# Rows, weight pairs and MLP weights move in smaller transfers spread over the steps; first and last norms in halves; softmax sums inverted per sequence

### What does this kernel compute?

```python
x = x + _layernorm(_L0_attn_ref(_layernorm(x), W_Q, W_K, W_V, W_O, b_Q, b_K, b_V, b_O))
x = x + _layernorm(_L0_ffn_ref(_layernorm(x), gate_W_packed, gate_scales, ...))
# attention
q, k, v = (einsum('bpd,hde->bphe', x, W) + b for W, b in ...)
scores = einsum('bqhe,bkhe->bhqk', q, k) / sqrt(128)
attn = softmax(where(causal, scores, -100000.0))
z = einsum('bkhe,bhqk->bqhe', v, attn)
out = einsum('bqhe,hed->bqd', z, W_O) + b_O
# MLP
gate, up = xt @ Wg.T, xt @ Wu.T          # Wg, Wu, Wd dequantised from 4 bits
out = (gelu_tanh(gate) * up) @ Wd.T
```

### What was edited?

- Start: x of chunk 0 comes in four transfers of one tile; its statistics and the inverse roots are taken in halves, and each tile is normalised, transposed and signalled by itself, the first half through `ubank`. The first scores are now part of step 0, behind q and k of step 1, and the values come ahead of the transposed probabilities.
- `send_around` is cut in `send` and `fetch`; the weight pairs of the next step are issued between them. One pair of q and k swaps places with two of v.
- The x rows: `x_in` (at steps 3, 5), the store of x1 (11, 13) and `x_res` (15, and 1 of the next chunk) move in halves, where they moved whole at steps 14 and 10.
- A dequantised MLP piece has eight slots in a chunk instead of seven. The loads into `weights` are of two pieces, one a step, instead of six.
- `invert_sums` inverts two of four columns at a time, and POOL waits for each half.
- End: the last two gate and up products of the last chunk are issued one step earlier together; the last norm reads the banks directly, in halves, and the output is stored in halves.

```diff
-    def send_around(n):
+    def send(n):
         i = n % 2
         sp.wait_ge(s.turned, 2 * n + 2)
...
+    def fetch(n):
+        i = n % 2
         if n >= 2:
             sp.wait_ge(s.full, nth(("z", n - 2)))
         sp.wait_ge(s.sent, 16 * (n + 1))
...
-    sp.dma_start(mem.x_in[:], chunk(x_v, 0)).then_inc(s.x, 16)
+    for t in range(TT):
+        sp.dma_start(mem.x_in[:, t:t + 1], x_v[:, t:t + 1, :]).then_inc(s.first_x[t], 16)
...
     for n in range(STEPS_ALL):
         c, j = n // HEADS, n % HEADS
-        send_around(n)
+        send(n)
         for pair in pairs_of_step(n + 1):
             load_pair(pair)
+        fetch(n)
...
-        if c and j == 10:
-            finish(c)
-            if c == 1:
-                sp.wait_ge(s.stored, 16)
-        if j == 14 and 0 < c + 1 < NCH:
-            next_x(c + 1, chunk(x_v, c + 2) if c + 1 < NCH - 1 else chunk(x1_v, 0))
-        if c == NCH - 1:
-            for q in range(NT // 2):
-                if j == min((6 * q + 5) // 2, HEADS - 2) + 1:
-                    load_w4(q)
+        if j in (3, 5):
+            next_x(c, (j - 3) // 2)
+        elif c and j in (11, 13):
+            store_x1(c, (j - 11) // 2)
+        elif j == 15:
+            load_res(c, 0)
+            if c == NCH - 1:
+                load_res(c, 1)
+        elif c and j == 1:
+            load_res(c - 1, 1)
+        if c == NCH - 1 and j >= 2:
+            load_w4(j - 2)
+    for unit in range(HEADS - 2, PIECES // 2):
+        load_w4(unit)
...
-W4_SLOTS = [1, 3, 5, 7, 9, 11, 13]
+W4_SLOTS = [1, 3, 5, 7, 9, 11, 13, 15]
...
     def invert_sums(n, i):
-        dve.wait_ge(s.exp, 2 * n + 2)
-        dve.reciprocal(mem.rsum[i][:], mem.sums[i][:]).then_inc(s.rsum, 1)
+        for b in range(2):
+            dve.wait_ge(s.exp, 2 * n + b + 1)
+            dve.reciprocal(mem.rsum[i][:, 2 * b:2 * b + 2],
+                           mem.sums[i][:, 2 * b:2 * b + 2]).then_inc(s.rsum, 1)
...
     def normalise(n, i):
-        pool.wait_ge(s.rsum, n + 1)
         for b in range(2):
+            pool.wait_ge(s.rsum, 2 * n + b + 1)
...
-    for part in range(6):
-        finish_y(part, NCH)
+    for i in range(2):
+        dve.wait_ge(s.last_down, i + 1)
+        for t in (2 * i, 2 * i + 1):
+            last = dve.bn_stats(mem.stats[:, t, :], mem.obank[i][:, t % 2, :])
+        after(last)
+        half_moments(i)
+    dve.wait_ge(s.y_stored, NCH * 16)
+    dve.wait_ge(s.yres, NCH * 16)
+    for i in range(2):
+        dve.wait_ge(s.rstd, y_norm(NCH) + i)
+        for t in (2 * i, 2 * i + 1):
+            last = dve.tensor_scalar(y[:, t, :], mem.obank[i][:, t % 2, :], mem.mv[:, t, 0:1],
+                                     mem.rstd[:, t:t + 1], ALU.subtract, ALU.mult)
+        after(last)
+        t = 2 * i
+        dve.tensor_tensor(y[:, t:t + 2, :], y[:, t:t + 2, :], x_res[:, t:t + 2, :],
+                          ALU.add).then_inc(s.last_y, 1)
```

More of the change, by code:

```diff
@@ L41 @@
     PAIRS += [both("o", "o", h), both("q", "k", h + 4), both("q", "k", h + 5), both("o", "o", h + 2),
-              both("v", "v", h + 4), both("v", "v", h + 6), both("q", "k", h + 6),
+              both("q", "k", h + 6), both("v", "v", h + 4), both("v", "v", h + 6),
               both("q", "k", h + 7)]
@@ L54, in piece_of_step, with w4_place @@
     return None
+def w4_place(unit):
+    q, r = unit // 3, unit % 3
+    return 4 * q + 2 * r if r < 2 else 2 * NT + 2 * q
 def pairs_of_step(n):
@@ L99, in step_plan @@
                 ("z", n - 1), ("gu", 3), ("out", n - 1)]
+    values = [("v", t) for t in range(TT)]
+    if n == 0:
+        return [("q", 1), ("k", 1), ("scores", 0), *values, ("T", 0), ("scores", 1)]
     plan = [("q", n + 1), ("k", n + 1), ("T", n)]
@@ L108, in step_plan @@
         plan += [("z", n - 2)]
[L109 to L113, removed]
+    plan += [("pT", n - 1), ("scores", n + 1)]
+    return plan + values if n > 1 and n % HG == 1 else plan
 STEPS = [(n, kind, m) for n in range(STEPS_ALL + 1) for kind, m in step_plan(n)]
@@ L299, in __init__ @@
         self.w4_all = [sem(f"w4_loaded{q}") for q in range(NT // 2)]
+        self.first_x = [sem(f"first_x_loaded{t}") for t in range(TT)]
+        self.first_xn = sem("first_xn_ready")
+        self.first_xT = sem("first_half_xT_ready")
+        self.first_hi = sem("first_half_xT_hi")
         self.x = sem("x_loaded")
@@ L338, in __init__ @@
         self.down_used = sem("down_evacuated")
+        self.last_down = sem("last_down_ready")
+        self.last_y = sem("last_y_ready")
         self.y = sem("y_ready")
@@ L347, in x1_norm @@
 def x1_norm(c):
-    return 2 * c + 1
+    return 2 * c + 2
 def next_norm(c):
-    return 2 * c + 2
+    return 2 * c + 3
 def y_norm(c):
-    return 2 * NCH + 2 * c + (1 if c < NCH else 0)
+    return 2 * NCH + 2 * c + (2 if c < NCH else 1)
 def y_next_norm(c):
-    return 2 * NCH + 2 * c + 2
+    return 2 * NCH + 2 * c + 3
 def mlp_plan(c, j):
     ahead = [("gu", j + 2)] if c < NCH - 1 or j + 2 < NT else []
-    if c == 0 and j < 2:
-        ahead = []
+    if c == 0 and j < 3:
+        ahead = [("gu", 4)] if j == 0 else []
+    if c == NCH - 1 and j >= NT - 4:
+        ahead = [("gu", NT - 2), ("gu", NT - 1)] if j == NT - 4 else []
     if j == NT - 3:
@@ L387, in slot @@
         return (m - 2) % 3 if m < NT - 2 else m - NT + 3
+    if n == NCH * NT - 1:
+        return 0
     return 1 if m == NT - 1 else m % 3
@@ L396, in load_program, with part_of, load_w4 @@
 def load_program(sp, mem, s, x_v, w_pairs, biases, words_v, scales_v, w4_v, x1_v, turned_v, out_v):
+    half = TT // 2
     def chunk(view, c):
         return view[:, c * TT:(c + 1) * TT, :]
[L401 to L407, removed]
+    def part_of(view, c, i):
+        return view[:, c * TT + i * half:c * TT + (i + 1) * half, :]
+    def load_w4(unit):
+        q, r = unit // 3, unit % 3
+        if r < 2:
+            sp.wait_ge(s.full, nth(("k", (NCH - 1) * HEADS + 2 * q + r)))
+        else:
+            sp.wait_ge(s.full, nth(("v", (NCH - 1) * (HEADS // HG) + (2 * q + 1) // HG, TT - 1)))
+        sp.wait_ge(s.w4_stored, 32 * PIECES)
+        at = w4_place(unit)
         for part in range(2):
-            sp.dma_start(mem.w4_all[part][:, 6 * q:6 * q + 6].bitcast(F32),
-                         w4_v[part][:, 6 * q:6 * q + 6]).then_inc(s.w4_all[q], 16)
+            sp.dma_start(mem.w4_all[part][:, at:at + 2].bitcast(F32),
+                         w4_v[part][:, 2 * unit:2 * unit + 2]).then_inc(s.w4_all[q], 16)
     def load_pair(n):
@@ L415, in load_pair, with next_x, store_x1, load_res @@
         sp.dma_start(mem.raw[:, n % RAW], w_pairs[n]).then_inc(s.w[n % RAW], 16)
[L417 to L424, removed]
+    def next_x(c, i):
+        if c:
+            sp.wait_ge(s.xn, c)
+        else:
+            sp.wait_ge(s.first_xn, TT)
+        if c == NCH - 1:
+            sp.wait_ge(s.stored, 32 * (NCH - 2))
+        src = part_of(x_v, c + 1, i) if c < NCH - 1 else part_of(x1_v, 0, i)
+        sp.dma_start(mem.x_in[:, i * half:(i + 1) * half], src).then_inc(s.x, 16)
+    def store_x1(c, i):
+        sp.wait_ge(s.res_used, (c - 1) * 2 + i + 1)
+        sp.dma_start(part_of(x1_v, c - 1, i),
+                     mem.stream[:, i * half:(i + 1) * half]).then_inc(s.stored, 16)
+    def load_res(c, i):
+        if c:
+            sp.wait_ge(s.res_used, c * 2)
+        sp.dma_start(mem.x_res[:, i * half:(i + 1) * half], part_of(x_v, c, i)).then_inc(s.xres, 16)
     def w4_load(n):
@@ L460, in load_program @@
             sp.dma_start(mem.bias_o[:], bo.partition_broadcast(P)).then_inc(s.bias, 16)
-    sp.dma_start(mem.x_res[:], chunk(x_v, 0)).then_inc(s.xres, 16)
     for n in pairs_of_step(0):
         load_pair(n)
-    next_x(0, chunk(x_v, 1))
     for n in range(STEPS_ALL):
         c, j = n // HEADS, n % HEADS
-        send_around(n)
+        send(n)
         for pair in pairs_of_step(n + 1):
             load_pair(pair)
+        fetch(n)
         if n == HEADS - 1:
@@ L492, in finish_y @@
         sp.dma_start(dst, mem.stream[:]).then_inc(s.y_stored, 16)
-        if c < NCH:
-            sp.dma_start(mem.x_res[:], chunk(x1_v, c)).then_inc(s.yres, 16)
-    sp.wait_ge(s.stored, 16 * (NCH - 1))
+        sp.dma_start(mem.x_res[:], chunk(x1_v, c)).then_inc(s.yres, 16)
+    sp.wait_ge(s.stored, 32 * (NCH - 1))
     for c in range(NCH):
@@ L504, in load_program @@
             else:
-                sp.wait_ge(s.xn, NCH + 1)
+                sp.wait_ge(s.xn, NCH)
             sp.dma_start(mem.x_in[:], chunk(x1_v, c + 1)).then_inc(s.x, 16)
@@ L509, in load_program @@
         finish_y(c)
-    finish_y(NCH)
-    sp.wait_ge(s.y_stored, 16 + NCH * 16)
+    for i in range(2):
+        sp.wait_ge(s.last_y, i + 1)
+        sp.dma_start(part_of(out_v, NCH - 1, i),
+                     mem.stream[:, i * half:(i + 1) * half]).then_inc(s.y_stored, 16)
+    sp.wait_ge(s.y_stored, 16 * NCH + 32)
 def scalar_program(act, mem, s):
@@ L565, in scalar_program @@
     weights_hi(0)
+    act.wait_ge(s.first_xT, 1)
```

(94 more changed lines are left out.)

### What does the profiler show before the change?

The page is one execution under the profiler, slowest core; times in us unless marked ns, Lnnn a source line. Parts: engine busy times, 40 slices in busy tenths (PEclk is TensorE's granted clock), DMA queues, the critical chain, the costliest instruction groups (busy, mean ns, idle before and its releaser), DMA issues.

```text
span 1670.3 us, 28222 instructions
## 1 busy us (share of the span) xinstructions
PE 1599.6 (96%) x9600; PEld 1411.1 (84%) x9600; DVE 1046.7 (63%) x2944; ACT 975.3 (58%) x2433; POOL 715.7 (43%) x1065
## 2 busy tenths in 40 slices
PE   5999999999999999999999999899999999999997
PEld 4878888898888889889888888788888888888886
DVE  3555666666677667667666766656556565565664
ACT  4776766676666767667666665644444444444443
POOL 3565454454344445445445444433333333333332
PEclk8999999999999999999999999999999999999999
DMA  3444343434334334433434445571010000000000
GB/s 120 149 138 130 122 133 120 129 127 148 103 128 145 127 111 144 135 123 106 152 113 132 131 127 173 182 253 39 13 39 26 14 26 24 28 26 13 26 26 13
DMA packets 152399, 167.69 MB, mean 100 GB/s; under 512 B 14912, under 2 KB 129728, under 8 KB 152256
## 3 DMA queue, kind: packets, MB, share of 16 engines
q1 hardware_dynamic: 152256, 165.89, 31.0%
HBM read 94.53 MB, written 71.30 MB: 99 GB/s over the span
## 4 chain that ended last, share of the span: by engine, by line
PE 72%; DMA 11%; ACT 6%; SPq 5%; DVE 4%; issue 2%; POOL 0%; POOLq 0%; DVEq 0%; ACTq 0%
PE fbank L639 12%; PE fbank L641 12%; PE fbank L640 12%; DMA turned_scratch<-turned 7%; PE obank L641 5%; PE obank L639 5%; PE obank L640 5%; PE ubank L639 5%; PE ubank L640 5%; PE ubank L641 5%; SPq L450 3%; PE ubank L663 2%; DMA back<-turned_scratch 2%; PE fbank L737 2%; DMA w_raw<-in_w_pairs 1%
## 5 line engine op out<-in xcount | busy, mean ns | idle before, releaser
L639 PE MATMUL fbank<-xnT_hi,weights 128*128 128x512 f32 x768 | 307.8, 401 | 5.2 <-POOL weights L1111 3.8
L640 PE MATMUL fbank<-xnT_lo,weights 128*128 128x512 f32 x768 | 306.7, 399 | 0.0
L641 PE MATMUL fbank<-xnT_hi,weights 128*128 128x512 f32 x768 | 306.5, 399 | 0.0
L1141 POOL TENSOR_TENSOR pT_lo<-back,pT_hi 128x512 fp32r<-128x512 f32 x128 | 165.7, 1294 | 246.9 <-ACT pT_hi L601 246.9
L1104 POOL TENSOR_SCALAR probs<-probs,rsum 128x128 f32<-128x128 f32 (+1 forms) x512 | 213.8, 437 | 115.1 <-DVE rsum L833 115.0
L550 ACT ACTIVATE w_raw<-fbank 128x512 f32<-128x512 f32 x128 | 76.4, 597 | 265.7 <-PE fbank L641 265.7
L641 PEld LDWEIGHTS fbank<-xnT_hi,weights 128*128 128x128 f32 x768 | 146.3, 190 | 35.5
L826 DVE CUSTOM_DVE_ANT_0 probs<-ubank,mask 128x128 f32<-128x128 f32 (+1 forms) x512 | 155.1, 355 | 32.8 <-PE ubank L641 31.8
L639 PEld LDWEIGHTS fbank<-xnT_hi,weights 128*128 128x128 f32 x768 | 146.4, 191 | 31.9 <-issue 4.3
L640 PEld LDWEIGHTS fbank<-xnT_lo,weights 128*128 128x128 f32 x768 | 146.5, 191 | 25.0
L913 DVE SCALAR_TENSOR_TENSOR w_raw<-w_raw,fbank 128x512 f32<-128x512 f32 x128 | 88.0, 687 | 116.5 <-ACT w_raw L550 116.5
(11 more groups left out here) (108 smaller groups left out, 4568.6 us busy)
## 6 DMA issues: line engine op xcount, KB each, us to landing
turned_scratch<-turned SPq DMA_DIRECT2D x128, 384.0 KB, 2.5
back<-turned_scratch SPq DMA_DIRECT2D x512, 96.0 KB, 2.2
w_raw<-in_w_pairs SPq DMA_DIRECT2D x32, 256.0 KB, 3.0
w_hi_scratch<-w_hi SPq DMA_DIRECT2D x48, 128.0 KB, 2.0
w_lo_scratch<-w SPq DMA_DIRECT2D x48, 128.0 KB, 2.0
weights<-w_hi_scratch SPq DMA_DIRECT2D x8, 768.0 KB, 5.5
weights<-w_lo_scratch SPq DMA_DIRECT2D x8, 768.0 KB, 7.4
x_in<-in_x SPq DMA_DIRECT2D x8, 512.0 KB, 4.0
```

Source lines behind the costliest of these rows:

```text
L639: nc.tensor.matmul(out, a[0], b[0], start=start, stop=False, skip_group_check=skip)
L640: nc.tensor.matmul(out, a[0], b[1], start=False, stop=False, skip_group_check=skip)
L641: return nc.tensor.matmul(out, a[1], b[0], start=False, stop=stop, skip_group_check=skip)
L1141: pool.tensor_tensor(lo[:].rearrange("p u b (a j) -> p (u b) a j", j=32), mem.back[m % 2][:, :, 0:2].rearrange("p a u b j -> p (u b) a j") ...
```

### What were the times without the change?

| | before |
|---|---|
| median of 3 runs | 1664.73 us (1664.3 to 1670.06) |
| profiled execution | 1672.13 us, its span 1670.3 us |
| PE busy | 1599.6 us (96%) |
| DVE, ACT, POOL busy | 1046.7, 975.3, 715.7 us |
| DMA engines busy, attention | 0.3 to 0.5 in most slices, 0.7 in the last |
| issue to landing, median | 2.5 us `turned_scratch`, 2.2 us `back`, 3.0 us `w_raw` |
| PE waits: `kT_lo`, `pT_lo`, `v_lo`, `weights` | 22.6, 10.1, 4.7, 3.8 us |
| first matmul; last matmul ends | 10.46; 1659.6 us |
| TensorE clock 20 to 30, 30 to 41 us | 0.79, 0.72 |

### What did the forecast say?

TensorE was taken to bound the kernel, busy 1599.6 of 1670.3 us, so at most 70.7 us idle plus low-clock losses could be had. Terms 18 + 5 + 5 + 4 = 32 us gave 1633 us, range 1618 to 1652 us.

### What happened to the run time?

Faster: a run takes 3.8% less time than it did.

The changed kernel takes 1606.07 us (median of 4 runs, 1603.82 to 1607.93) against 1667.39 us for the kernel before in the same comparison: the ratio is 0.9623, 95% interval 0.9599 to 0.9647, so 61 us less. The prediction was 1633 us, and its range, 1618 to 1652 us, lay above what was measured. The profiled execution's span is 1604.8 us against 1670.3 us; TensorE's idle time in it fell from 70.7 us to 26.9 us, and its busy time from 1599.6 to 1577.9 us with the same 9600 matmuls, so the same work ran for less time at a low clock. The traces are of one execution each and differ by 65.5 us, the medians by 61 us.

What follows compares the result with a forecast made beforehand.

Steps and rivals of the forecast that it cites:

- chunks 1 to 7: Attention: 1 MB of x rows moved at step 10 makes pT late; halves at other steps give back half the idle, 18 us.
- the weight pairs of chunk 0: Chunk 0: ScalarE waited 10.8 us for weight pairs issued behind the reload; issuing them ahead gains 5 us.
- the head: Program start: first matmul 1.5 us earlier through tiles and halves, and no projection pause for first scores; 5 us together.
- the part on the first scores: Head: projections no longer pause for the first scores, with waits of 1.9 and 3.0 us, then clock 0.79 and 0.72.
- the step on the first norm: Head: first matmul at 10.46 us stands behind four normalised tiles; tiles and halves should start them 1.5 us earlier.
- Tail: End: ScalarE's 1.1 us copy goes, half the statistics, scaling and adding overlaps, gate and up run ahead; 4 us.
- The strongest way to the other side: Finer transfers, eighth piece and pairs ahead delay the reload; pT late 0.2 us in each of 128 steps, about 1675 us.

### Why was the prediction wrong?

The change made the kernel 61 us faster (1606.07 against 1667.39 us, ratio 0.9623, interval 0.9599 to 0.9647); 32 us had been forecast. The way and the main mechanisms were right. Two of the four terms were far too small: chunks 1 to 7 (18 us forecast, 35 us in the traces) and the weight pairs of chunk 0 (5 us forecast, 15 to 18 us by experiment). In the head, the part on the first scores was wrong.

The main cause, worth 24 to 26 us: where the rows of x move. The kernel before put 512 KB of x1 to be stored and 512 KB of x_res to be loaded right ahead of one store of turned probabilities, in each of chunks 1 to 7, and just ahead of them the 384 KB of a dequantised piece. In chunk 2, the first and the last of the piece's four transfers (SyncE, ahead of the rows), then TensorE's two gaps behind, their length in square brackets:

```profile
393.87 0.43 SPq L436 DMA_DIRECT2D w_hi_scratch<-w_hi  x1
...
395.31 0.63 SPq L430 DMA_DIRECT2D scale<-in_scales  x1
...
409.51 0.36 PE L639 MATMUL fbank<-pT_hi,v_hi 128*128 128x256 f32 x1 [1.68 <-POOL pT_lo L1141]
...
412.27 0.80 PE L663 MATMUL ubank<-k_early,q_early 128*128 128x128 f32 x2 [1.36 <-DVE kT_lo L813]
```

All transfers go through one queue, and the reload is issued only when the store has landed: 4.8 us after the store here, and 4.8 to 6.0 us in chunks 2 to 7 (in chunk 1 the queue first waited 2.9 us for the x1 rows, then 3.0 us passed). TensorE stood still 2.2 to 3.3 us a few steps later in each of the seven chunks. With the moves alone put back at their old steps the changed kernel took 1632.28 us, and with the moves alone spread in the kernel before that one went from 1666.15 to 1640.75 us. ScalarE's waits for the reload show it over the whole run (total us, times, longest). Before:

```profile
ACT pT_hi L601 <- DMA back<-turned_scratch: 51.1, 30, 4.2
```

After:

```profile
ACT pT_hi L654 <- DMA back<-turned_scratch: 22.0, 24, 4.4
```

With the row moves alone put back in the changed kernel:

```profile
ACT pT_hi L656 <- DMA back<-turned_scratch: 55.4, 31, 5.4
```

The Trainium skill says in "DMA: Bandwidth & Descriptors", section "Queues, rings and completion order", that descriptors are consumed on each DMA engine in ring order. The timelines of chunk 2 agree: store to reload was 2.5 us behind 256 KB of rows and 2.8 us behind 512 KB, both at a step without a piece, and 3.9 us (moves put back) and 4.8 us (kernel before) behind 1 MB of rows and a piece.

The load of x_in at step 14 did the same on a smaller scale, which the prediction did not name. In chunks 1 to 6 of the kernel before, 512 KB of x_in and a piece stood ahead of the store of step 15, and its reload followed after 3.7 to 5.6 us; behind the four that took 4.8 us or more TensorE had a gap of 0.6 to 1.3 us at the start of the next chunk, 3.6 us together. With the row moves spread no gap over 0.3 us is left there; with the moves put back, the two reloads that took over 4 us (4.1 and 5.5 us) had gaps of 1.0 and 1.3 us behind them again.

Point by point:

- Chunks 1 to 7, forecast 18 us. The step was: about 31 us of idle time and 9 us of low clock, "I expect half of it back" (half of 40 is 20, and 18 was written). Measured in the two traces: 35 us (932.1 to 897.0 us), of which 23 us are idle time, 29.1 to 5.9 us, and 12 us low clock. The half was a guess with no row behind it, and it is the step that failed: the row moves had caused nearly all of it, and with them nearly all came back. Each chunk had one large cluster of gaps, 18.9 us in all seven, from the moves at step 10. Of the 35 us the row moves carry 24 us (put back in the changed kernel) to 31 us (changed alone in the kernel before). Another 2.9 us are three gaps at steps 9 and 10 of chunk 7, which stay when the row moves alone are changed; the MLP weights were loaded there in groups of 1.5 MB and now come in 512 KB a step (read from the traces, not run by itself). Most of the distance between 24 and 31 us is low clock: 6.3 us came back with the moves put back, 10.7 us went with the moves changed alone.
- Chunk 0, forecast 5 us, and the head, forecast 5 us. Measured together 23.7 us. The mechanism was right: ScalarE, which works in order, stood before weight pairs issued behind the reload, and z, pT and k waited behind it. With the pairs alone put behind the reload again the kernel took 1623.75 us, 15 to 18 us more, all of it in chunk 0, and ScalarE's waits for pairs went from 3.8 to 28.8 us. This is the second step that failed by its size, 5 us for 15 to 18 us: it was priced by one 10 us stretch with 3.6 us idle, and by ScalarE's waits of 10.8 us for pairs from 83 us on, where the whole of head and chunk 0 had 25.8 us of such waits, 27.5 us idle and a mean clock of 0.95 over 167 us, an estimated 8 us more. What is left of the 23.7 us for the head is an estimated 6 to 9 us.
- Within the head the step on the first norm held in kind and came out larger: the first projection starts 3.4 us earlier (13.82 to 10.39 us), where 1.5 us had been forecast; the norm in tiles and halves was not run by itself. The step on the first scores did not: with the first scores alone put back ahead of step 0 the kernel took 1608.41 us, some 2 us more. Two waits of 1.9 us returned and the low clock between 20 and 41 us did not. What brought that clock stays open: the second wait was shorter than the 3.0 us of the kernel before, and with the row moves alone changed the same stretch had waits of 1.9 and 4.6 us and a mean clock of 0.92, against 0.76 before.
- Tail, forecast 4 us: the time behind the last matmul fell from 10.7 to 7.5 us and the wait of 1.4 us ahead of the last down product went, 4.6 us. This step held, as far as the traces tell; it was not run by itself.
- Not forecast: the wait of 2.1 us between attention and MLP, where TensorE stood before the first down product for the last attention output, is gone, as a further gate and up product now runs there.
- The strongest way to the other side (finer transfers and pairs ahead delay every reload) did not come about: with pairs ahead ScalarE waited only 4.6 us for the reload in chunk 0, at most 1.3 us at a time.
- Two parts of the change are worth nothing that can be measured: with the sums inverted whole again the kernel took 1605.23 us, with whole row transfers at steps of their own 1605.42 us.
- The row moves (24 to 26 us) and the place of the weight pairs (15 to 18 us) are shown by experiment. The other 17 to 22 of the 61 us are read from the traces; the eighth slot, the new order of the pairs and the loads of MLP weights in smaller groups were not run by themselves.

### What carries over to other kernels?

Where a latency-bound round trip shares one queue with bulk transfers, look for the bulk issued just ahead of it, add up all of it, and give each bulk transfer a step of its own; whether it is then cut in halves may matter nothing. Where engines work in order, issue first what the in-order engine meets first, even if the transfer on the critical chain then lands a little later. When the same cluster of gaps returns once per chunk with one source, count it whole when that source goes, not half, and price a wait by all the steps in which it stands, not by one stretch.

### What did the runs show of the hardware?

The clock after such a cluster is not a constant price. Windows of the kernel before, at the clusters of chunks 3 and 4 (same columns as above):

```profile
540.00:550.00 10.00, 7.57 (x48) 6.50 (x47) 6.34 (x25) 6.66 (x22) 5.41 (x8) 1.00 0.57 187
...
670.00:680.00 10.00, 7.60 (x46) 6.67 (x44) 6.18 (x23) 5.43 (x16) 5.44 (x9) 0.89 0.50 157
```

and one of the changed kernel with the row moves put back, chunk 2:

```profile
380.00:390.00 10.00, 7.10 (x45) 5.89 (x44) 6.92 (x31) 6.33 (x21) 5.38 (x8) 1.00 0.61 193
```

Both stretches of the kernel before have 2.4 us of idle time, made of gaps of 1.0 and 1.4 us, and one kept the full clock where the other fell to a mean of 0.89; the third has 2.9 us and kept it as well, while chunk 2 of the kernel before, with gaps of 1.7 and 1.4 us, fell to a mean of 0.66 between 410 and 420 us. The Trainium skill tells in "TensorE: Matmul & The Clock Gate", section "Part 1: The HAM clock gate", of two levels, 1.2 and 2.4 GHz, set by how busy the engine has lately been; means between them are then a mix of both, and the falls behind gaps agree. Which cluster is followed by a fall these runs do not tell, so the low clock read from one trace is a price with a spread: an estimated 0 to 3.4 us per cluster in the kernel before (10 us at 0.66 being the 3.4 us).
